# A graph-convolution kernel: one store and one load move from SyncE's queue to ScalarE's

**Profile.** The page is one execution under the profiler, slowest core; times in us unless marked ns, Lnnn a source line. Parts: engine busy times, 40 slices in busy tenths (PEclk is TensorE's granted clock), DMA queues, the critical chain, the costliest instruction groups (busy, mean ns, idle before and its releaser), DMA issues.

```text
span 505.8 us, 11578 instructions
## 1 busy us (share of the span) xinstructions
PE 493.2 (98%) x3274; PEld 314.1 (62%) x3274; DVE 343.4 (68%) x929; ACT 275.5 (54%) x903; POOL 226.7 (45%) x199
## 2 busy tenths in 40 slices
PE   8999999999999999999999999999999999999993
PEld 7566573775667565676747656665747756575531
DVE  4988484776848676676938768584956769387526
ACT  5887371774636554564627655464626746275510
POOL 2004233277433764267522775247642773337700
PEclk9999999999999999999999999999999999999998
DMA  8799969999699979999699996999699995998031
GB/s 250 253 366 359 376 207 303 309 333 364 210 337 339 374 256 271 327 357 371 199 317 346 373 342 206 336 332 378 202 300 362 350 364 180 325 355 280 0 84 41
DMA packets 145103, 147.14 MB, mean 291 GB/s; under 512 B 54976, under 2 KB 104128, under 8 KB 145088
## 3 DMA queue, kind: packets, MB, share of 16 engines
q1 hardware_dynamic: 145088, 146.95, 89.6%
HBM read 142.74 MB, written 4.19 MB: 291 GB/s over the span
## 4 chain that ended last, share of the span: by engine, by line
PE 96%; DMA 1%; DVE 1%; ACT 1%; issue 0%; POOL 0%; DVEq 0%; POOLq 0%
PE Y L793 45%; PE FB L744 25%; PE MB L770 20%; PE Y L707 2%; PE Y L709 1%; PE MB L780 1%; DMA L<-in_adj 1%; PE Y L683 1%; ACT A L429 1%; PE MB L693 0%; PE FB L693 0%; ACT K L442 0%; PE FB L780 0%; DVE stats L615 0%; PE Y L693 0%
## 5 line engine op out<-in xcount | busy, mean ns | idle before, releaser
L793 PE MATMUL Y<-K,Z 128*64 128x512 f32 x1024 | 230.1, 597 | 0.0
L442 ACT ACTIVATE K<-MB 128x512 f32<-128x512 f32 (+3 forms) x285 | 147.5, 523 | 72.9 <-PE MB L770 70.3
L355 POOL TENSOR_TENSOR K<-K,A 128x512 f32<-128x512 f32 x106 | 134.4, 1281 | 79.6 <-DVE K L543 79.6
L543 DVE TENSOR_TENSOR K<-FB,K 128x512 f32<-128x512 f32 x106 | 72.8, 687 | 111.9 <-PE FB L744 111.8
L793 PEld LDWEIGHTS Y<-K,Z 128*64 128x64 f32 x1024 | 69.2, 137 | 127.4 <-issue 125.4
L770 PE MATMUL MB<-ident,K 128*128 128x128 f32 x960 | 140.5, 273 | 1.2 <-ACT K L442 1.0
L550 DVE CUSTOM_DVE_ANT_0 K<-FB,A 128x512 f32<-128x512 f32 (+3 forms) x214 | 119.5, 570 | 8.2 <-DVE FB L543 0.6
L543 DVE TENSOR_TENSOR FB<-FB,K 128x512 f32<-128x512 f32 (+3 forms) x214 | 119.7, 573 | 6.8 <-PE FB L744 4.5
L770 PEld LDWEIGHTS MB<-ident,K 128*128 128x128 f32 x960 | 111.1, 140 | 4.1 <-issue 1.8
L744 PE MATMUL FB<-ident,L 128*128 128x128 f32 x768 | 113.4, 275 | 0.3 <-DMA L<-in_adj 0.2
L744 PEld LDWEIGHTS FB<-ident,L 128*128 128x128 f32 x768 | 87.5, 140 | 27.6 <-issue 17.9
(11 more groups left out here) (72 smaller groups left out, 196.6 us busy)
## 6 DMA issues: line engine op xcount, KB each, us to landing
K<-in_adj SPq DMA_DIRECT2D x80, 1024.0 KB, 8.8
L<-in_adj SPq DMA_DIRECT2D x96, 512.0 KB, 6.8
Z<-in_x SPq DMA_DIRECT2D x32, 128.0 KB, 7.3
HY<-in_x SPq DMA_DIRECT2D x8, 512.0 KB, 8.9
out<-HY SPq DMA_DIRECT2D x7, 512.0 KB, 4.8
out<-HY SPq DMA_DIRECT2D x1, 256.0 KB, 2.6
out<-HY SPq DMA_DIRECT2D x2, 128.0 KB, 2.1
K<-in_L_gnn_U SPq DMA_DIRECT2D x1, 128.0 KB, 2.9
```

What stands on the lines that cost most here:

```text
L355: pool.tensor_tensor(K[:, I, S, t, :], K[:, I, S, t, :], A[:, a_at[n]:a_at[n + 1]], ALU.mult).then_inc(pool_joined, 1)
L442: act.activation(K[:, S, I, t, 0:P * w], MB[:, j % NMB, 0:P * w], ACT.Copy, accum_out=deg_parts[:, W * S + t, part:part + 1]).then_inc(mir ...
L543: dve.tensor_tensor(goal, bank, own, ALU.add).then_inc(add_done, 1)
L793: last = pe.matmul(Y[C * h:C * (h + 1), k, :], Z[:, W * R + t, :], K[:, R, 2 * k + h, t, :], start=(R == 0 and t == 0), stop=(R == NS - 1 ...
```

**Starting point.**

| | before |
|---|---|
| median of 3 runs, us | 508.18 (507.42 to 509.17) |
| the profiled execution: time, span, us | 507.6, 505.8 |
| mean granted TensorE clock | 0.996 |
| TensorE busy, us (share of the span) | 493.2 (98%) |
| VectorE, ScalarE, GpSimd busy, us | 343.4, 275.5, 226.7 |
| chain that ended last, share of TensorE | 96% |
| 7 stores of 512 KB from H, median us to landing | 4.8 |
| 8 loads of 512 KB into H, median us to landing | 8.9 |

**Reference program.**

```python
Ws = 0.5 * (W + jnp.swapaxes(W, -1, -2))        # W is adj
A = jax.nn.sigmoid(U @ U.T)
K = Ws * A[None, :, :]
deg = jnp.maximum(K.sum(axis=-1), EPS)
d = jax.lax.rsqrt(deg)
K = K * d[:, :, None] * d[:, None, :]
y = w_scale * jnp.einsum('bnm,bmc->bnc', K, x)
out = _layernorm(x + y, axis=-1)
```

**Patch.** The store of a batch's outcome and the second load of x leave SyncE's order. ScalarE issues them: the store at the head of step 2 of its turn, from turn 2 on, and the load at the head of step 10, from turn 1 on. The semaphores waited for stay the same. The last batch's own store in three parts stays on SyncE.

```diff
+    STORE_AT, LOAD_H_AT = 2, 10
...
-            def batch(b, loads_h, stores):
+            def batch(b):
                 load_square(b, 0, 0)
                 load_pair(b, 0, 1)
                 load_z(b, 0)
                 load_pair(b, 0, 2)
-                if stores:
-                    store(b - 2)
                 load_pair(b, 0, 3)
                 load_z(b, 1)
-                if loads_h:
-                    if stores:
-                        sp.wait_ge(out_stored, (b - 1) * 16)
-                    else:
-                        sp.wait_ge(logits_made, NR)
-                    load_h(b - 1)
                 load_square(b, 1, 1)
...
-            store(B - 2)
-            sp.wait_ge(out_stored, (B - 1) * 16)
-            load_h(B - 1)
...
+            def store(b):
+                act.wait_ge(hp_step, b * HP_STEPS + HP_STEPS)
+                act.dma_start(out_v[b], H).then_inc(out_stored, 16)
+
+            def load_h(b, stored):
+                if stored:
+                    act.wait_ge(out_stored, b * 16)
+                else:
+                    act.wait_ge(logits_made, NR)
+                act.dma_start(H, x_v[b]).then_inc(h_loaded, 16)
+
+            def batch(b, first, last, stores):
                 for s in range(NF):
+                    if stores and s == STORE_AT:
+                        store(b - 2)
+                    if not first and s == LOAD_H_AT:
+                        load_h(b - 1, stores)
...
-            batch(0, True, False)
-            with act.Fori(1, B) as b:
-                batch(b, False, False)
-            batch(B, False, True)
+            batch(0, True, False, False)
+            batch(1, False, False, False)
+            with act.Fori(2, B) as b:
+                batch(b, False, False, True)
+            batch(B, False, True, True)
```

More of the change, by code:

```diff
@@ L324, in batch @@
                 load_square(b, 3, 3)
[L326 to L329, removed]
-            store(B - 2)
-            sp.wait_ge(out_stored, (B - 1) * 16)
-            load_h(B - 1)
+            batch(0)
+            with sp.Fori(1, B) as b:
+                batch(b)
             for steps, t0, t1 in ((LAST_STEPS, 0, HT), (2 * LAST_STEPS, HT, HT + W), (2 * LAST_STEPS + 1, HT + W, T)):
@@ L469, in last_deviation @@
                                scale=1.0 / C).then_inc(last_std, 1)
-            def batch(b, first, last):
+            def store(b):
[8 more added lines that the diff above has]
+            def batch(b, first, last, stores):
                 for s in range(NF):
+                    if stores and s == STORE_AT:
+                        store(b - 2)
+                    if not first and s == LOAD_H_AT:
+                        load_h(b - 1, stores)
                     if first:
```

**After the run.** The kernel needs nearly the same time, 0.47% more.

The changed kernel takes 510.32 us (median of 11 runs, 508.26 to 511.73), the kernel before 507.83 us beside it (506.80 to 509.22). The ratio is 1.0047, with a 95% interval from 1.0035 to 1.0058: about 2.5 us slower. The profiled execution took 510.32 us with a span of 508.3 us.

A forecast was written before the change was run, and what follows sets the result against it. TensorE, busy 493.2 of the 505.8 us span, was taken to bound the kernel. The sum was 508.2 us plus 1.2 for the last turn, less 0 to 0.2 for earlier loads: 509.3 us, range 507.6 to 511.6.

The forecast's parts named there:

- Earlier loads of adj can give back at most about 0.2 us: SyncE's queue: without the store and load of x, loads of adj may start earlier, gaining at most about 0.2 us.
- The middle turns cost nothing: Middle batches: the store's issue moves the first mirror copy some 0.25 us; three mirror banks and ScalarE's short waits absorb it.
- The load at step 10 is free: ScalarE's step 10: the load's issue comes just ahead of the product copy for which ScalarE idles 8.93 us.
- In the last turn the first mirror copy starts 1.4 us later: Last turn: GpSimd ends at 480.29 us, the issue takes 0.39 us, so the copy starts no earlier than 480.7, not 479.29.
- 1.2 us of the 1.4 reach the end: Last turn: TensorE's fourth mirror needs the delayed bank; 1.2 us of the copy's 1.4 us delay was taken to reach the end.
- the likeliest outcome: Whole kernel: a time within 0.3% of before, chance 0.54, against 0.09 for faster and 0.37 for slower.
- The rival in the prediction: Six middle batches: ScalarE's issue takes about 1 us, TensorE waits some 0.4 us each, about 512 us; no chance of its own.

**Why the prediction was right in place and short in size.**

The cause of the measured loss is ScalarE's wait in the last turn. There the store stands ahead of the first mirror copy in ScalarE's order and waits for GpSimd, and TensorE, with three mirror banks full, waits for ScalarE: 1.80 us where it waited 0.32 us, and this is 1.48 of the 2.5 us. With that turn's store and load put back on SyncE and the other turns left on ScalarE, the kernel took 506.88 us against 507.29 before (ratio 0.9989, 0.9978 to 1.0000); with that turn alone moved it took 509.99 us (ratio 1.0053, 1.0039 to 1.0067).

- "Earlier loads of adj can give back at most about 0.2 us": nothing contradicts it. SyncE waits for free buffers and not for its own issues; with two DMAs a turn fewer it only waited longer for fills, 248.6 us in place of 210.6. The Trainium skill says of the queues in "DMA: Bandwidth & Descriptors", section "Issuing engines are not separate DMA queues", that issuing from several engines saves only the issuing sequencer's time. The trace agrees, with the addition that this time was not wanted here. The kernel with only the middle turns moved was 0.4 us under before (0 to 1.1 us by its interval), so the bound of 0.2 us itself is not shown.
- "The middle turns cost nothing": right. The mirror copy behind the store begins 0.52 us late, and by the fourth copy ScalarE has caught up; TensorE doesn't wait there. With the middle turns alone on ScalarE the time is that of before or a little less (506.88 us against 507.29).
- "The load at step 10 is free": nothing contradicts it. The load now lands after 14.3 us in place of 8.9, and its first user comes later still (issue at 78.4, addition at 109.1 us).
- "In the last turn the first mirror copy starts 1.4 us later": right, with 1.48 us measured: 1.04 us for the wait on GpSimd, and 0.44 us for the issue. The wait alone, with no DMA on ScalarE, brought 508.91 us against 507.29.
- "1.2 us of the 1.4 reach the end": too small. The prediction gave no reason for the part that it let go, and no part was let go: TensorE's wait there grew from 0.32 to 1.80 us, and the stretch from the long run of products behind it to the end of the span took 23.7 us before and after, so all of the added 1.48 us reach the end. That is 0.3 us of the shortfall.
- The larger part of the shortfall has no term in the sum, which held a loss of 1.1 us where 2.5 us were measured (0.47%, 0.35% to 0.58%), so that the likeliest outcome, a change within 0.3%, did not come. What it left out, and two traces show, is TensorE's clock. In part of the executions the granted clock falls to 0.50 of full speed for some 3 us soon after this wait, and another 1.57 us go. One of the two traces is of the unaltered changed kernel; the other trace of that kernel, with the same wait of 1.80 us, shows a full clock. The Trainium skill, "TensorE: Matmul & The Clock Gate", section "What's actually happening", describes a gate that is set by how busy TensorE has been recently, watched in a window that doesn't reset when the kernel starts, so that the moment of a change varies from run to run. The two traces of one kernel fit that; no run here shows what decides between them.
- That the lowered clock belongs to the wait is shown by counting. Of 21 executions with the last turn's store on ScalarE (the changed kernel twice, and that turn alone moved) 8 have a mean clock of 0.992 or less, and with the wait made longer 3 of 5. None has among 49 others: 26 of the kernel before, 11 with the last turn back on SyncE, 6 with the wait alone (1.36 us), and 6 of the changed kernel with TensorE's idle time filled by 15 useless transposes. How much of the loss it makes up is not shown. The filled kernel took 509.32 us, against 510.07 us for the unaltered one beside it, but the intervals of the two ratios (1.0023 to 1.0048, and 1.0041 to 1.0068) overlap, so that the filling pays is likely and not shown by the times.

That 510.32 us lies within the range of 507.6 to 511.6 us is in part luck: the prediction gave no working for the upper end, and what its sum left out fell into that room. The rival in the prediction, an issue of 1 us that makes each middle turn lose 0.4 us, fell: the store's issue takes 0.39 to 0.44 us.

In sum, about 1.48 us are lost in each of the three traces taken of a last turn with the store on ScalarE and nothing else added to it (a wait of 1.80 to 1.84 us in place of 0.32), and 1.57 us are added in some executions. How large a part of the executions that is stays open: the mean clock also falls in the stretch after TensorE's last work, so that it doesn't separate them cleanly. Nor is the clock shown to be all of the rest. The medians lie above the trace's loss also where no execution had a mean clock under 0.994: by 1.6 us against 1.04 with the wait alone, and by 2.1 us against 1.4 with the idle time filled, in both cases within the interval. The first 48 us scatter by almost 2 us in executions of one kernel, which hides differences of this size in single traces.

**What to carry to other kernels.**

A DMA that is issued by a computing engine brings its wait into that engine's order; check the place in every turn, the peeled last one above all, where neighbouring engines run ahead and the slack that hides the wait in the steady turns is missing. Moving two DMAs a turn off a queue that waits for buffers gained nothing that could be measured here. Where the pace-setting TensorE gets a new wait of a microsecond or two, reckon the wait in full and look at the granted clock behind it, in more than one trace. Here the change without its last turn kept the time of before.

**What was not expected of the hardware.**

- The same 1.80 us of TensorE idle time was followed by a full clock in one execution and by some 3 us at half clock in another; 2.84 us of idle time was followed by half clock in the execution that was traced. In both falls TensorE had been at work again for more than a microsecond: it resumed at 480.86 and 482.79 us, and the clock fell at about 482.3 and 484.1 us.
- A load of 512 KB into H landed after 14.3 us on ScalarE's queue beside SyncE's loads of adj, and after 8.9 us within SyncE's own order (medians of 8); in the last turn, with the loads of adj over, it landed after 4.0 us on ScalarE's queue (the kernel with that turn alone moved).
- ScalarE's issue of the load, which has nothing left to wait for in the middle turns, ran beside an activation: in one turn the issue began at 137.43 us within an activation of 137.32 to 137.94 us, and ScalarE's next ones followed with no gap. Only the store's issue, behind its wait, was paid for with 0.44 us.
